# Elementwise work of two low-rank branches moved between GpSimd, VectorE and ScalarE in a four-layer kernel

### What does this kernel compute?

```python
# x: (8, 128, 512)
x = x + (x @ W0.T + bias0 + (x @ A0[id0[b]].T) @ B0[id0[b]].T)      # rank 16
x = x + x @ W1[id1[b]].T                                            # 512x512 per sequence
y = (x * (position < length[b])).sum(features) / length[b]          # one number per token
x = x + x * sigmoid(conv5(y))                                       # convolution over the tokens
x = x + x @ W3.T + bias3 + scale[id3[b]] * (x @ A3[id3[b]].T) @ B3[id3[b]].T
```

### Which lines change?

GpSimd keeps only its set-up work and now adds the identities of W0 and W3. VectorE takes `lower_a0`, `lower_b0`, `lower_a3`, `lower_b3` and W1's identities. ScalarE scales A3 and writes its hi part. ScalarE's order in layer 0 becomes four A parts, then four B parts; VectorE's new work stands at set places in its order.

```diff
         @block.gpsimd
-            def lower_a0(b): ...          # wait a0_hi_ready, subtract 128x128
-            def lower_b0(b): ...          # wait b0_hi_ready, subtract 32x512
-            def split_a3(b): ...          # scale, copy to hi, subtract: three operations
-            def lower_b3(b): ...          # wait b3_hi_ready, subtract 32x512
-            def add_identity_w1(b): ...   # two halves, 128x256 each
+            def add_identity(w_raw, c, loaded, done):
+                diagonal = w_raw[:, c, c * P:(c + 1) * P]
+                pool.wait_ge(loaded[c], DMA)
+                nc.gpsimd.tensor_tensor(diagonal, diagonal, identity, ALU.add).then_inc(done, 1)
...
-            for b in range(GROUP):
-                lower_a0(b)
-                lower_b0(b)
-            lower_a0(GROUP)
-            lower_b0(GROUP)
-            for b in range(GROUP + 1, B):
-                lower_a0(b)
-            add_identity_w1(0)
-            for b in range(GROUP + 1, B):
-                lower_b0(b)
-            add_identity_w1(1)
-            split_a3(0)
-            add_identity_w1(2)
-            lower_b3(0)
-            for b in range(B - 1):
-                if b + 3 < B:
-                    add_identity_w1(b + 3)
-                split_a3(b + 1)
-                lower_b3(b + 1)
+            for c in range(C):
+                add_identity(w0_raw, c, w0_loaded, w0_plus_i)
+            for c in range(C):
+                add_identity(w3_raw, c, w3_loaded, w3_plus_i)

         @block.scalar
-            def raise_b3(b):
+            def raise_a3(b):
                 act.wait_ge(ab3_loaded[b % 2], DMA * (b // 2 + 1))
                 if b >= 2:
                     act.wait_ge(l3_done, b - 1)
+                if b > 0:
+                    act.wait_ge(a3_lo_ready, b)
+                nc.scalar.activation(a_scaled[:, :, :], ab3_raw[:, b % 2, A_COLS].rearrange("p (c r) -> p c r", c=C), ACT.Copy,
+                                     scale=ab3_raw[:, b % 2, C * R + D:]).then_inc(a3_scaled, 1)
+                act.wait_ge(a3_scaled, b + 1)
+                nc.scalar.copy(a3_cat[:, b % 2, :, :, 0, :], a_scaled[:, :, :].unsqueeze(2).broadcast_to([P, C, 2, R])).then_inc(a3_hi_ready, 1)
+
+            def raise_b3(b):
                 nc.scalar.copy(b3_cat[:, b % 2, :], ab3_raw[0:LOW, b % 2, B_COLS]).then_inc(b3_hi_ready, 1)
...
-            for b in range(B):
+            for b in range(GROUP):
+                raise_a0(b)
+            for b in range(GROUP):
+                raise_b0(b)
+            for b in range(GROUP, B):
                 raise_a0(b)
                 raise_b0(b)
             raise_h0(0)
...
+            raise_a3(0)
             raise_b3(0)
             for b in range(B):
                 raise_x2T(b)
...
                 if b + 1 < B:
+                    raise_a3(b + 1)
                     raise_b3(b + 1)

         @block.vector
+            def lower_a0(b): ...          # the four that GpSimd had,
+            def lower_b0(b): ...          # with the same waits and shapes
+            def lower_a3(b): ...          # (lower_a3 is the subtraction alone)
+            def lower_b3(b): ...
+            def add_identity_w1(b): ...
...
-            dve.wait_ge(identity_ready, 1)
             for c in range(C):
-                add_identity(w0_raw, c, w0_loaded, w0_plus_i)
                 lower_x(0, c)
                 lower_w0(c)
...
             for c in range(C):
                 lower_x(1, c)
+            for b in range(GROUP):
+                lower_a0(b)
             dve.wait_ge(length_ready, 1)
             nc.vector.reciprocal(inv_length[:, :], length[:, :]).then_inc(inv_length_ready, 1)
+            dve.wait_ge(identity_ready, 1)
             make_band()
+            for b in range(GROUP):
+                lower_b0(b)
+            lower_a0(GROUP)
+            lower_b0(GROUP)
+            for b in range(GROUP + 1, B):
+                lower_a0(b)
+            add_identity_w1(0)
             lower_h0(0)
             for half in range(2):
                 lower_w1(0, half)
-            for c in range(C):
-                add_identity(w3_raw, c, w3_loaded, w3_plus_i)
             for oc in range(C):
                 lower_x1T(0, oc)
+            for b in range(GROUP + 1, B):
+                lower_b0(b)
             for c in range(C):
                 lower_w3(c)
+            add_identity_w1(1)
             lower_w1(1, 0)
             lower_h0(1)
             lower_w1(1, 1)
             sum_x2(0)
             for oc in range(C):
                 lower_x1T(1, oc)
+            add_identity_w1(2)
+            lower_a3(0)
+            lower_b3(0)
             for b in range(B):
...
                 lower_h3(b)
                 if b + 2 < B:
                     lower_w1(b + 2, 1)
+                if b + 1 < B:
+                    lower_a3(b + 1)
+                    lower_b3(b + 1)
+                if b + 3 < B:
+                    add_identity_w1(b + 3)
```

More of the change, by code:

```diff
@@ L264, in _ @@
                            allow_small_or_imprecise_dtypes=True).then_inc(position_ready, 1)
-            pool.wait_ge(zero_ready, 1)
             pool.wait_ge(identity_ready, 1)
-            for b in range(GROUP):
-                lower_a0(b)
-                lower_b0(b)
-            lower_a0(GROUP)
-            lower_b0(GROUP)
-            for b in range(GROUP + 1, B):
-                lower_a0(b)
-            add_identity_w1(0)
-            for b in range(GROUP + 1, B):
-                lower_b0(b)
-            add_identity_w1(1)
-            split_a3(0)
-            add_identity_w1(2)
-            lower_b3(0)
-            for b in range(B - 1):
-                if b + 3 < B:
-                    add_identity_w1(b + 3)
-                split_a3(b + 1)
-                lower_b3(b + 1)
+            for c in range(C):
+                add_identity(w0_raw, c, w0_loaded, w0_plus_i)
+            for c in range(C):
+                add_identity(w3_raw, c, w3_loaded, w3_plus_i)
         @block.scalar
@@ L418, in lower_x, with lower_a0, lower_b0 @@
                 subtract(by_batch(x_lo[g], c), x_chunk(g, c), by_batch(x_hi[g], c)).then_inc(x_lo_ready, 1)
[L420 to L423, removed]
+            def lower_a0(b):
+                a_in = ab0_raw[b][:, A_COLS].rearrange("p (c r) -> p c r", c=C).unsqueeze(2).broadcast_to([P, C, 2, R])
+                dve.wait_ge(a0_hi_ready, b + 1)
+                subtract(a0_cat[:, b, :, :, 1, :], a_in, a0_cat[:, b, :, :, 0, :]).then_inc(a0_lo_ready, 1)
+            def lower_b0(b):
+                dve.wait_ge(b0_hi_ready, b + 1)
+                subtract(b0_cat[0:G, b, :], ab0_raw[b][0:G, B_COLS], b0_cat[0:G, b, :]).then_inc(b0_lo_ready, 1)
             def lower_w0(c):
@@ L431, in lower_w3, with add_identity_w1, lower_a3, lower_b3 @@
                 subtract(w3_lo[:, c, :], w3_raw[:, c, :], w3_hi[:, c, :]).then_inc(w3_lo_ready, 1)
+            def add_identity_w1(b):
+                for half in range(2):
+                    d = diagonals(w1_raw[b % 4], half)
+                    dve.wait_ge(w1_loaded[half][b % 4], DMA * (b // 4 + 1))
+                    if b == 0:
+                        dve.wait_ge(identity_ready, 1)
+                    nc.vector.tensor_tensor(d, d, identity.unsqueeze(1).broadcast_to([P, 2, P]), ALU.add).then_inc(w1_plus_i, 1)
+            def lower_a3(b):
+                dve.wait_ge(a3_hi_ready, b + 1)
+                subtract(a3_cat[:, b % 2, :, :, 1, :], a_scaled[:, :, :].unsqueeze(2).broadcast_to([P, C, 2, R]),
+                         a3_cat[:, b % 2, :, :, 0, :]).then_inc(a3_lo_ready, 1)
+            def lower_b3(b):
+                dve.wait_ge(b3_hi_ready, b + 1)
+                subtract(b3_cat[0:G, b % 2, :], ab3_raw[0:G, b % 2, B_COLS], b3_cat[0:G, b % 2, :]).then_inc(b3_lo_ready, 1)
             def lower_w1(b, half):
```

### What does the profiler show before the change?

One profiled execution on the slowest core, in us unless ns is written; L12 is line 12 of the kernel. 1 busy time (PEld: TensorE's weight loads), 2 busy tenths in 40 slices (PEclk: granted clock), 3 DMA queues, 4 the chain that ended last, 5 costly groups with the idle time before them and its releaser, 6 DMA issues.

```text
span 105.8 us, 1677 instructions
## 1 busy us (share of the span) xinstructions
PE 94.0 (89%) x514; PEld 77.0 (73%) x514; DVE 70.0 (66%) x108; ACT 54.4 (51%) x100; POOL 57.6 (55%) x74
## 2 busy tenths in 40 slices
PE   4999999968991079999999999999999999999970
PEld 3767888657980057989888888888888788888840
DVE  2153559993069999377998687787686877724530
ACT  2443479972095660059875465555854655516200
POOL 6600003999999970000799969759399380643100
PEclk9999999999999655999999999999999999999999
DMA  1989996888899999400040785774946024020022
GB/s 48 271 248 272 379 365 176 251 278 293 279 223 356 411 381 370 189 11 0 0 116 5 198 300 209 205 307 129 333 160 203 0 99 112 0 105 0 19 80 99
DMA packets 8942, 19.78 MB, mean 187 GB/s; under 512 B 998, under 2 KB 2278, under 8 KB 8934
## 3 DMA queue, kind: packets, MB, share of 16 engines
q1 hardware_dynamic: 8688, 19.54, 54.9%
q0 software_dynamic: 96, 0.01, 0.7%
q10 hardware_dynamic: 150, 0.13, 0.4%
HBM read 17.58 MB, written 2.10 MB: 186 GB/s over the span
## 4 chain that ended last, share of the span: by engine, by line
PE 61%; POOL 11%; DMA 8%; DVE 7%; SPq 4%; ACT 4%; issue 1%; DVEq 1%; POOLq 0%; ACTq 0%
DMA x_raw<-xT_dram 8%; PE bank L633 8%; PE bank L596 7%; PE bank L641 7%; PE bank L597 7%; PE bank L634 7%; PE bank L601 7%; POOL b_cat L227 6%; DVE w_lo L414 4%; POOL a_cat L222 4%; PE bank L656 4%; PE bank L611 3%; DVE w_raw L423 3%; ACT x_hi L297 3%; PE bank L558 2%; PE bank L570 2%
## 5 line engine op out<-in xcount | busy, mean ns | idle before, releaser
L248 POOL TENSOR_TENSOR b_cat<-ab_raw,b_cat 32x512 fp32r<-32x512 f32 x8 | 12.8, 1605 | 24.9 <-ACT b_cat L328 24.9
L414 DVE TENSOR_TENSOR x_lo<-x_raw,x_hi 128x512 fp32r<-128x512 f32 (+1 forms) x16 | 17.0, 1077 | 7.4 <-ACT x_hi L297 5.8
L414 DVE TENSOR_TENSOR w_lo<-w_raw,w_hi 128x512 fp32r<-128x512 f32 (+1 forms) x16 | 16.8, 1067 | 5.7 <-ACT w_hi L315 5.7
L633 PE MATMUL bank<-w_hi,x2T_hi 128*128 128x512 f32 x32 | 13.6, 426 | 0.0
L634 PE MATMUL bank<-w_lo,x2T_hi 128*128 128x512 f32 x32 | 12.6, 393 | 0.0
L558 PE MATMUL bank<-x_hi,w_hi 128*128 128x512 f32 x16 | 7.5, 470 | 5.7 <-DVE x1T_lo L447 5.6
L222 POOL TENSOR_TENSOR a_cat<-w_raw,a_cat 128x128 fp32r<-128x128 f32 x6 | 3.1, 534 | 13.2 <-ACT a_cat L319 13.2
L315 ACT CAST w_hi<-w_raw 128x1024 fp32r<-128x1024 f32 x8 | 8.3, 1048 | 3.5 <-POOL w_raw L254 3.5
L227 POOL TENSOR_TENSOR b_cat<-w_raw,b_cat 32x512 fp32r<-32x512 f32 x6 | 10.0, 1683 | 0.0
L362 ACT CAST x2T_hi<-bank 128x512 fp32r<-128x512 f32 x8 | 4.7, 589 | 8.5 <-PE bank L611 8.5
L641 PE MATMUL bank<-w_hi,x2T_lo 128*128 128x512 f32 x32 | 8.8, 396 | 0.0
(11 more groups left out here) (84 smaller groups left out, 238.2 us busy)
## 6 DMA issues: line engine op xcount, KB each, us to landing
w_raw<-w1T_dram SPq DMA_DIRECT2D x8, 512.0 KB, 5.8
x_raw<-w1T_dram SPq DMA_DIRECT2D x8, 512.0 KB, 5.9
ab_raw<-ab_dram SPq DMA_DIRECT2D x8, 288.5 KB, 4.6
out_dram<-w_raw SPq DMA_DIRECT2D x7, 256.0 KB, 2.0
w_raw<-ab_dram SPq DMA_DIRECT2D x6, 288.0 KB, 5.3
x_raw<-xT_dram SPq DMA_DIRECT2D x5, 256.0 KB, 8.7
w_raw<-w0T_dram SPq DMA_DIRECT2D x4, 256.0 KB, 5.9
w_raw<-w3T_dram SPq DMA_DIRECT2D x4, 256.0 KB, 5.2
```

What stands on the lines that cost most here:

```text
L248: nc.gpsimd.tensor_tensor(b_lo, ab3_raw[0:G, b % 2, B_COLS], b_lo.bitcast(F32), ALU.subtract).then_inc(b3_lo_ready, 1)
L414: return nc.vector.tensor_tensor(out_, full, hi.bitcast(F32), ALU.subtract)
L633: nc.tensor.matmul(ps, hi[:, tokens(c)], w3_hi[:, c, :], start=(c == 0), stop=False)
```

### What were the times without the change?

| What | Value |
|---|---|
| median of 3 runs | 107.39 us (106.6 to 107.9) |
| profiled execution: its time / its span | 107.36 us / 105.8 us |
| PE (TensorE) busy | 94.0 us, 89% |
| DVE (VectorE) busy | 70.0 us, 66% |
| POOL (GpSimd) busy | 57.6 us, 55% |
| ACT (ScalarE) busy | 54.4 us, 51% |
| chain that ended last | PE 61%, POOL 11%, DMA 8%, DVE 7%, ACT 4% |

### Did it help?

Faster: a run takes 6.2% less time than it did.

| | before | after |
|---|---|---|
| time, median of 4 runs | 107.50 us (106.6 to 107.9) | 100.93 us (100.21 to 101.93) |
| profiled execution: time / span | 107.36 / 105.8 us | 100.67 / 99.1 us |
| first full-width matmul of layer 3 | 52.34 us | 45.28 us |
| from there to the last matmul of layer 3 | 49.61 us | 49.98 us |

The ratio is 0.9378, with a 95% interval of 0.9284 to 0.9471. Executions of one kernel can lie 2 us and more apart, the longer ones mostly at a lower mean clock of TensorE, and the ratios here leave out those more than 1.5% above the kernel's fastest. The last two rows of the table are the profiled executions' and say where the gain lies: 7.06 us are won before layer 3 starts, 0.37 us are lost behind that, and 7.06 - 0.37 = 6.7 us is the difference of the spans.

A forecast was written before the change was run, and what follows sets the result against it. It took TensorE to bound the second half (6.98 us per batch) and operand preparation the first. Gains of 9.5 to 10 us less losses gave net about 7.2: 107.4 - 7.2 - 0.4 = 99.8 us, range 96.5 to 103.

The forecast's parts named there:

- the slowing by busy GpSimd: VectorE before x1T_lo: beside busy GpSimd four 128-column additions take 3.01 us, where 128 columns cost 0.29 us alone.
- the earlier start: A gain of 0.5 to 1 us, listed beside those for the hole, the clock and the wait on a_cat.
- The hole: End of layer 0: TensorE's 5.61 us idle before its last column, waiting for x1T_lo, goes; gain 5.6 us.
- The wait on the A operand: TensorE's wait on a_cat goes; gain 1.1 us.
- The clock: After the hole, 11 matmuls 0.43 us apart instead of 0.23, at about half clock; gain 2.2 us.
- The wait on the first h0_lo: VectorE's added subtractions and w1's identities before h0_lo, some 6 us, leave about 0.5 us of wait.
- The wait on the second h0_lo: Second half's h0_lo, behind w3's subtractions and w1[1]'s identity on VectorE, costs about 1.3 us.
- The delay by x2T_lo in the first batch: The first layer 3 loses about 0.7 us for x2T_lo.
- the steady part: VectorE gains about 1.6 us per batch on 5.2, just under TensorE's 6.98; 0.4 us charged for x2T_lo's lost slack.
- the strongest way to a slower kernel: VectorE overruns 6.98 us per batch by 1 us and TensorE's clock falls: about 109 us; slower has chance 0.04.

### Why was the prediction right?

**The main cause.** The kernel got 6.6 us faster because VectorE writes one operand 7.7 us earlier, and most of that comes from taking GpSimd's work away from beside it. TensorE had idled 5.61 us in front of layer 0's last column, for x1T_lo, which VectorE wrote from 36.93 us on; now it is written from 29.21 us on and TensorE wants it at 32.80. With GpSimd's A and B subtractions of layer 0 alone moved to VectorE it was written from 32.04 us on, 4.9 us earlier. And nine GpSimd subtractions that nobody needs, put into the changed kernel at 16 to 29 us, brought it from 100.9 back to 108.4 us, against 107.7 for the kernel before. The forecast named this hole, this operand and the slowing by busy GpSimd, and all three held.

**The 7.7 us, by the traces,** are roughly 3.5 for VectorE's instructions that GpSimd no longer slows (w1's pair of subtractions 4.03 to 2.62 us, w3's four identities from 3.01 us to the 0.89 that VectorE needs for them with GpSimd idle), 0.9 for those identities' own time, now on GpSimd, and 3.4 for the earlier start of w1's split (29.94 to 26.56 us).

**That start is where the forecast had the wrong reason.** It said that w1's split waited because w1[0]'s identity stood behind nine subtractions in GpSimd's queue. There are thirteen, and the queue was the smaller part: with those identities ahead of the last three of them the split started at 28.82 us, only 1.1 us earlier, and the second identity then waited for w1[0]'s load. The other 2.3 us are the load. Once w0's identities no longer stand in VectorE's queue it is issued at 18.86 instead of 20.33 us, and its second half is used at 25.38 us, where with w0's identities on VectorE it was used at 28.2 us at the earliest. The forecast had at most "0.5 to 1 for the earlier start" for it. As the hole closed either way, the wrong reason didn't show in the time.

**Order against sharing.** The forecast gave both what stands ahead of the operand and the slow instructions as reasons, and both hold. With only w3's identities moved behind the operand, the kernel before took 103.9 us, a gain of 4, of which about 2 are the clock that held. Moving w1[0]'s identities forward on GpSimd on top of that gave 103.2 us once and 106.3 to 106.6 three times: the hole closed and a wait as long opened further on, where GpSimd's subtractions now slowed VectorE. In the changed kernel the place of w3's identities made no difference (100.85 against 100.93 us), since the operand had over 2 us to spare. So order pays part of the way while GpSimd is busy. How much it would pay without the sharing, in the kernel before, no run shows.

**The terms of the sum, by size,** in the profiled executions. The hole: 5.6 forecast, 5.61 gone. The wait on the A operand: 1.1 forecast, 1.06 gone. The clock: 2.2 forecast, only 0.6 gained, since the clock fell again behind a wait of only 0.85 us, and eight matmuls ran 0.43 us apart instead of 0.23 (8 x 0.20 = 1.6 us). This is the term that was mis-sized most. The wait on the first h0_lo: 0.5 forecast, 0.85 measured, of it 0.74 by the late load. The wait on the second h0_lo: 1.3 forecast, none measured, because TensorE came there later by the slow matmuls; in the changed kernel with the first h0_lo put ahead of w1[0]'s identities, where the clock held, it was 0.87 us. The delay by x2T_lo in the first batch: 0.7 forecast, 0.37 measured. Without that last term the forecast had 7.9 us won up to layer 3, and 7.06 were.

The forecast also has a slip in its last line: the 0.4 us of the steady part is a loss, but it is taken off the time (107.4 - 7.2 - 0.4 = 99.8). With the right sign its own terms give 107.4 - 7.2 + 0.4 = 100.6 us. (Its gains, too, add up to 9.4 to 9.9, not 9.5 to 10.) Either figure is near 100.93 us in part by luck: the clock gave 1.6 us less than counted, and the waits and the steady part together cost about 1.7 us less. Nor does the clock alone set the time: of the four executions of the changed kernel, the one at full clock throughout took 101.19 us. What it waited for isn't known.

**The steady part:** 0.4 us charged, nothing measured. Batches behind the first follow each other every 6.97 to 7.00 us in both kernels, so VectorE's added work stayed within TensorE's time per batch, and the strongest way to a slower kernel, a VectorE that overruns the batch, didn't come about. With that work back on GpSimd the kernel took 100.15 us.

### What carries over to other kernels?

Before you give GpSimd elementwise work "because it is idle", look at what VectorE does at the same time. The price is not only GpSimd's own time but what it adds to each VectorE instruction beside it that reads two operands from SBUF, and it is paid wherever VectorE feeds the critical engine. Changing the order within such a stretch can win part of it (4 us here), but the next change of order only moved the wait; emptying one of the two engines went further. And when you take work off an engine early on, follow the buffers it frees: a load whose queue waits for them may be what sets the next hand-over.

### What did the runs show of the hardware?

In these traces a VectorE instruction beside GpSimd is slowed by about one GpSimd instruction, whatever its own size. In the kernel with nine added GpSimd subtractions, one timeline of both engines:

```profile
19.92 2.14 POOL L241 TENSOR_TENSOR masked<-position 32x512 f32<-32x512 f32 x2
20.03 1.07 DVE L481 SCALAR_TENSOR_TENSOR band<-identity_halo,conv_taps,band 128x128 f32<-128x128 f32 x1
```

Each band step takes 0.35 us in the changed kernel with GpSimd idle and 1.07 us in this row. The two GpSimd instructions beside it take 2.14 us, 1.07 each, as if the two engines took turns. A 512-column subtraction, 0.6 us with GpSimd idle, takes 1.2 us there. The Trainium skill says in "SBUF — State Buffer", section "Who interferes with whom", that a VectorE instruction with two SBUF inputs contends with a GpSimd instruction that reads SBUF, and that one with at most one SBUF input outside its 2-port modes does not. The traces agree on both: the four x1T_lo, which take one of their two operands from PSUM, take 2.73 us beside busy GpSimd (34.01 us in the kernel with w3's identities moved) and 2.73 us with it idle.

For a 32x512 subtraction of B's lo part GpSimd needs 1.27 us at the shortest and VectorE 0.6. The Trainium skill's "Trainium Architecture — The Big Picture", section "The five engines, in one table", has GpSimd at half VectorE's speed for elementwise work; this case agrees.

The granted clock didn't follow the length of the wait before it. It held at 2.4 GHz behind a wait of 2.66 us (w3's identities moved) and behind one of 0.87 us at 38 us (h0_lo first), and fell to 1.2 GHz for over 3 us behind one of 0.85 us in the changed kernel. The mean clock also differs between executions of one kernel (0.999 and 0.983 with w3's identities moved). Why it falls in one and not the other stays open.
